# Full attention: tails of six of eight half groups through the score banks, with ScalarE copies and GpSimd arithmetic

## The diff under test

For the first six half groups of a stage the reciprocals' spread (four transposes) and the projection (one product) are no longer written to the ring but to a score bank, where each takes a turn of its own between two units' scores. ScalarE copies the bank to SBUF (adding the output bias where there is one to add). GpSimd then multiplies, and GpSimd adds to the target. The sums stay in the ring. The places are other ones too: the sums come after unit 1 and the spread after unit 3 of the odd pass, the projection after unit 1 of the next even pass. The last two half groups of a stage go as before. The diff also removes what this function held for the causal case, which it isn't called for, and renames; those parts are left out here.

```diff
     for it in range(STEPS - 1):
         h = 2 * it + 3
-        at = [(h, 2), (h, 4), (h, 6)] if units(h) == 8 else [(h, 1), (h, 3), (h + 1, 1)]
-        for where, kind in zip(at, ("sums", "spread", "project")):
+        shared = it < STEPS - 2
+        for where, kind in zip(((h, 1), (h, 3), (h + 1, 1)) if shared else ((h, 2), (h, 4), (h, 6)),
+                               ("sums", "shared spread", "shared project") if shared else ("sums", "spread", "project")):
             tails_at[where].append((kind, it))
 
+    score_uses = [("turn", 0)]
+    for h in range(PASSES):
+        for n in range(UNITS):
+            score_uses.append(("score", h, n))
+            score_uses += [tail for tail in tails_at[h, n] if tail[0].startswith("shared")]
+            if n == TURN_AT and h + 1 < PASSES:
+                score_uses.append(("turn", h + 1))
+    score_use = {use: i for i, use in enumerate(score_uses)}
...
             for kind, it in tails_at[h, n]:
-                use_of[kind, it] = len(kinds)
-                kinds.append(kind)
+                if not kind.startswith("shared"):
+                    use_of[kind, it] = len(kinds)
+                    kinds.append(kind)
...
+            def weigh(it):
+                pool.wait_ge(s.s_read, score_use["shared spread", it] + 1)
+                width = spans[it][2]
+                nc.gpsimd.tensor_tensor(on[:, 0:width], on[:, 0:width], o_sb[:, 0:width], ALU.mult).then_inc(s.on_ready, 1)
+
+            def add_output(it):
+                pool.wait_ge(s.s_read, score_use["shared project", it] + 1)
+                G, first, width = spans[it]
+                to, source = output_of(it, o_sb[:, 0:width])
+                nc.gpsimd.tensor_tensor(to, to, source, ALU.add).then_inc(s.added, 1)
...
+            def shared_spread(it):
+
+                use = score_use["shared spread", it]
+                pe.wait_ge(s.inv_rows_ready, it + 1)
+                pe.wait_ge(s.s_read, use - 1)
+                for q in range(len(blocks(it))):
+                    mm = nc.tensor.transpose(s_ps[:, use % 2, 0, q * 128:(q + 1) * 128],
+                                             inv_rows[:, q * 128:(q + 1) * 128], ident[:])
+                mm.then_inc(s.sc, 1)
+
+            def shared_project(it):
+
+                use = score_use["shared project", it]
+                G, _, width = spans[it]
+                pe.wait_ge(s.on_ready, it + 1)
+                pe.wait_ge(s.s_read, use - 1)
+                nc.tensor.matmul(s_ps[:, use % 2, 0, 0:width], wo[:, G % 4, :], on[:, 0:width], start=True,
+                                 stop=True).then_inc(s.sc, 1)
...
             def copy_output(it):
-                act.wait_ge(s.pv, first_step(it + 1))
-                if it:
+                width = spans[it][2]
+                act.wait_ge(s.pv, UNITS * (it + 1))
+                if it == STEPS - 1:
                     act.wait_ge(s.on_ready, it)
-                nc.scalar.activation(o_sb[:], o_ps[:], ACT.Copy).then_inc(s.o_copied, 1)
+                elif it:
+                    act.wait_ge(s.added, it)
+                nc.scalar.activation(o_sb[:, 0:width], o_ps[:, 0:width], ACT.Copy).then_inc(s.o_copied, 1)
+
+            def take(to, kind, it):
+
+                use, width = score_use[kind, it], spans[it][2]
+                act.wait_ge(s.sc, use + 1)
+                source = s_ps[:, use % 2, 0, 0:width]
+                if bias and to is o_sb and spans[it][0] % 4 == 0:
+                    nc.scalar.activation(to[:, 0:width], source, ACT.Identity, bias=bo[:]).then_inc(s.s_read, 1)
+                else:
+                    nc.scalar.activation(to[:, 0:width], source, ACT.Copy).then_inc(s.s_read, 1)
...
                                          ACT.Exp, scale=SCALE).then_inc(s.s_read, 1)
-                    if n == turn_at(h) and h + 1 < PASSES:
+                    for kind, it in tails_at[h, n]:
+                        if kind == "shared spread":
+                            take(on, kind, it)
+                        elif kind == "shared project":
+                            take(o_sb, kind, it)
+                    if n == TURN_AT and h + 1 < PASSES:
                         rows(h + 1)
```

More of the change, by code:

```diff
@@ L1313, in attention, with blocks @@
     WARM, FILL, SLOTS_OF_PROB = 2, 4, 12
-    STEPS = 2 * GROUPS
+    UNITS = SEQ // 128
+    TURN_AT = UNITS - 2
+    spans = [(G, first, TB) for G in range(GROUPS) for first in range(0, SEQ, TB)]
+    STEPS = len(spans)
     PASSES = 2 * STEPS
[L1317 to L1323, removed]
     def place(h):
         it, pair = divmod(h, 2)
[L1328 to L1349, removed]
-    def maxima_through(h):
[L1353 to L1359, removed]
+        return it, pair, *spans[it]
+    def blocks(it):
+        _, first, width = spans[it]
+        return range(first // 128, (first + width) // 128)
+    all_maxima = [(h, r, q, kh) for h in range(PASSES) for kh in range(SEQ // TB) for q in reversed(blocks(h // 2))
+                  for r in (1, 0)]
+    pass_of = [h for h, _, _, _ in all_maxima]
+    ALL = len(all_maxima)
+    M0 = pass_of.count(0)
+    late_from = min(m for m, (_, _, q, kh) in enumerate(all_maxima) if kh or q >= 4)
+    first_of_group = {min(m for m in range(ALL) if place(pass_of[m])[2] == G): G for G in range(GROUPS)}
+    def maxima_through(h):
+        return sum(pass_of.count(i) for i in range(h + 1))
     last_maximum = {maxima_through(h) - 1: h for h in range(PASSES)}
@@ L1364, in needed @@
     def needed(h):
[L1366 to L1370, removed]
+        return min(maxima_through(min(h, PASSES - 1)) + 2, ALL)
     def issued(h, n):
-        lo, hi, at, share = START, needed(1), n, turn_at(0)
-        if h or n > turn_at(0):
-            before = h if n > turn_at(h) else h - 1
+        lo, hi, at, share = START, needed(1), n, TURN_AT
+        if h or n > TURN_AT:
+            before = h if n > TURN_AT else h - 1
             lo, hi = needed(before + 1), needed(before + 2)
-            share = units(before) - turn_at(before) + (turn_at(before + 1) if before + 1 < PASSES else 2)
-            at = n - turn_at(before) if before == h else n + units(before) - turn_at(before)
+            share = UNITS - TURN_AT + (TURN_AT if before + 1 < PASSES else 2)
+            at = n - TURN_AT if before == h else n + UNITS - TURN_AT
         done = lo + (hi - lo) * at // share
         return min(done - done % 2, ALL)
[L1383 to L1394, removed]
     values_at = collections.defaultdict(list)
     for it in range(STEPS):
-        count = steps(it % 2)
         if it == STEPS - 1:
-            for kt in range(count - 1):
+            for kt in range(UNITS - 1):
                 values_at[2 * it + 1, kt + 1].append((it, kt))
             continue
-        for kt in range(count // 2):
+        for kt in range(UNITS // 2):
             values_at[2 * it + 1, 2 * kt + 1].append((it, kt))
-        apart = min(2, units(2 * it + 2) // (count // 2))
-        for kt in range(count // 2, count):
-            values_at[2 * it + 2, apart * (kt - count // 2)].append((it, kt))
+            values_at[2 * it + 2, 2 * kt].append((it, kt + UNITS // 2))
     tails_at = collections.defaultdict(list)
@@ L1423, in attention @@
     for h in range(PASSES):
-        for n in range(units(h)):
+        for n in range(UNITS):
             for m in range(issued(h, n), issued(h, n + 1)):
@@ L1446, in attention @@
     for h in range(PASSES):
-        for n in range(units(h)):
+        for n in range(UNITS):
             reader_of[h, n], slot_of[h, n] = free.pop(0)
             for it, kt in values_at[h, n]:
-                free += [(first_step(it) + kt + 1, slot_of[2 * it + pair, kt]) for pair in range(2)]
-    diagonals = [(h, n) for h in range(PASSES) for n in range(units(h)) if causal and n // 4 == place(h)[3]]
-    mask_number = {at: i + 1 for i, at in enumerate(diagonals)}
+                free += [(UNITS * it + kt + 1, slot_of[2 * it + pair, kt]) for pair in range(2)]
     if not inter:
@@ L1505, in _, with output_of @@
                 item.landed(sp)
-        CONSTS = 8 if causal else 6
+        CONSTS = 6
+        def output_of(it, source):
+            G, first, width = spans[it]
+            to = target[:, G // 4 * SEQ:(G // 4 + 1) * SEQ]
+            if inter:
+                to = to.rearrange("p (t u) -> p u t", u=16)[:, first // 64:(first + width) // 64, :]
+                return to, source.rearrange("p (u t) -> p u t", t=64)
+            return to[:, first:first + width], source
         @block.gpsimd
@@ L1534, in invert_rows @@
                 pool.wait_ge(s.inv_ready, it + 1)
-                if it:
+                if it > STEPS - 2:
                     pool.wait_ge(s.on_ready, it)
[L1537 to L1546, removed]
+                count = 4 * len(blocks(it))
+                nc.gpsimd.tensor_copy(inv_rows[:, 0:32 * count].rearrange("p (c r) -> p c r", r=32),
```

(122 more changed lines are left out.)

62 lines of the change are left out of this document (28 added, 34 removed).

## What the kernel has to compute

```python
q, k, v = split_heads(x @ W_qkv + b_qkv)             # 16 heads, 1024 tokens, 8 channels each
dots = einsum('bhid,bhjd->bhij', q, k) * 8 ** -0.5
attn = softmax(dots, axis=-1)
out = einsum('bhij,bhjd->bhid', attn, v)
out = merge_heads(out) @ W_out + b_out
```

## Where the time went without the edit

| | |
|---|---|
| time, median of 3 runs | 2149.14 us (2148.05 to 2166.89) |
| the profiled execution | 2147.72 us, span 2146.0 us on the slowest core |
| TensorE busy | 1835.6 us (86%) |
| VectorE busy | 1526.7 us (71%) |
| ScalarE busy | 1141.4 us (53%) |
| GpSimd busy | 249.6 us (12%) |
| exponentials of full attention (ScalarE, L1817), 384 | 384.5 us busy, 1025 ns each; 121.9 us idle before them, 118.5 us of it until scores came |
| copies of the output (ScalarE, L1794), 128x512 | 593 ns each |
| score products (TensorE, L1668), 768 | 396 ns each; 18.8 us idle before them |

### Its profile

The page is one execution under the profiler, slowest core; times in us unless marked ns, Lnnn a source line. Parts: engine busy times, 40 slices in busy tenths (PEclk is TensorE's granted clock), DMA queues, the critical chain, the costliest instruction groups (busy, mean ns, idle before and its releaser), DMA issues. The chain is left out here.

```text
span 2146.0 us, 28532 instructions; the slowest of 8 cores (2130.7 to 2146.0 us)
## 1 busy us (share of the span) xinstructions
PE 1835.6 (86%) x10443; PEld 900.8 (42%) x10443; DVE 1526.7 (71%) x2376; ACT 1141.4 (53%) x1562; POOL 249.6 (12%) x458
## 2 busy tenths in 40 slices
PE   3678888989888888998878998988888888889888
PEld 2454222267442223664545454542222533336445
DVE  5795889567568984677995667658985668736575
ACT  4865677654327775547434442426776325553243
POOL 1010232000000001001221002000000031110000
PEclk7788899999999999999998999998999999999999
DMA  0011710011021000203220121053000251003102
GB/s 13 1 19 31 190 27 16 1 50 30 1 80 26 16 1 1 60 32 76 96 79 19 61 69 54 1 118 53 16 16 1 80 151 38 16 1 111 49 0 85
DMA packets 104651, 95.78 MB, mean 45 GB/s; under 512 B 52368, under 2 KB 75328, under 8 KB 104000
## 3 DMA queue, kind: packets, MB, share of 16 engines
q1 hardware_dynamic: 102944, 92.39, 15.8%
q10 hardware_dynamic: 1568, 1.57, 0.3%
HBM read 80.00 MB, written 13.43 MB: 44 GB/s over the span
## 5 line engine op out<-in xcount | busy, mean ns | idle before, releaser
L1841 DVE TENSOR_REDUCE a_halves<-a_ring 128x1 f32<-128x512 f32 x720 | 449.2, 683 | 52.0 <-PE a_ring L1621 50.9
L1817 ACT ACTIVATE a_prob<-a_s_ps 128x1024 f32<-128x1024 f32 x384 | 384.5, 1025 | 121.9 <-PE a_s_ps L1668 118.5
L1621 PE MATMUL a_ring<-stacks_k,stacks_q 64*128 64x512 bf16 x720 | 232.8, 397 | 34.9 <-DVE a_halves L1841 34.5
L1668 PE MATMUL a_s_ps<-stacks_q,stacks_k 64*128 64x512 bf16 x768 | 229.1, 396 | 18.8 <-ACT stacks_q L1786 12.6
L1689 PE MATMUL a_o_ps<-a_prob,v 128*9 128x512 f32 x1536 | 206.9, 611 | 18.1 <-ACT a_prob L1817 17.8
L1621 PEld LDWEIGHTS a_ring<-stacks_k,stacks_q 64*128 64x128 bf16 x720 | 55.0, 94 | 251.0 <-DVE a_halves L1841 192.3
L955 DVE TENSOR_TENSOR m_held<-m_held,m_wide 128x512 f32<-128x512 f32 x144 | 103.4, 736 | 45.0 <-DMA m_wide<-m_in_dram 44.7
L2362 ACT ACTIVATE a_prob<-a_s_ps 128x1024 f32<-128x1024 f32 (+3 forms) x96 | 74.6, 809 | 67.2 <-PE a_s_ps L2233 67.0
L2383 DVE TENSOR_REDUCE a_halves<-a_ring 128x1 f32<-128x512 f32 (+3 forms) x176 | 87.0, 554 | 19.5 <-PE a_ring L2204 12.2
L785 ACT ACTIVATE m_held_high<-m_held 128x512 fp32r<-128x512 f32 (+1 forms) x95 | 59.7, 630 | 75.3 <-DVE m_held L966 47.6
L966 DVE SCALAR_TENSOR_TENSOR m_held<-C_ps,L_ba,m_wide 128x512 f32<-128x512 f32 x96 | 72.0, 750 | 31.2 <-PE C_ps L694 29.8
(11 more groups left out here) (897 smaller groups left out, 3918.8 us busy)
## 6 DMA issues: line engine op xcount, KB each, us to landing
m_wide<-m_in_dram SPq DMA_DIRECT2D x160, 128.0 KB, 3.0
m_wide<-m_in_dram SPq DMA_DIRECT2D x64, 256.0 KB, 3.2
s_cb<-scan_rows SPq DMA_DIRECT2D x6, 1024.0 KB
s_cb<-scan_rows SPq DMA_DIRECT2D x10, 512.0 KB, 3.4
stacks_q<-heads SPq DMA_DIRECT2D x26, 192.0 KB, 3.7
heads<-part SPq DMA_DIRECT2D x12, 288.0 KB, 3.5
stacks_k<-heads SPq DMA_DIRECT2D x18, 192.0 KB, 4.4
heads<-part SPq DMA_DIRECT2D x24, 96.0 KB, 2.8
```

The lines of the kernel that those rows point to most:

```text
L1621: mm = nc.tensor.matmul(bank_of(m)[:, 0:keys], qs[rows, g, pair, q * 128:(q + 1) * 128], ks[rows, g, pair, kh * TB:kh * TB + keys], start= ...
L1668: mm = nc.tensor.matmul(s_ps[:, use % 2, r, off:TB], ks[rows, g, pair, n * 128:(n + 1) * 128], qs[rows, g, pair, half * TB + off:(half + 1 ...
L1817: nc.scalar.activation(prob[:, slot_of[h, n], :, off:TB], s_ps[:, use % 2, :, off:TB], ACT.Exp, scale=SCALE).then_inc(s.s_read, 1)
L1841: V.reduce_max(halves[:, h % 2, kh, at:at + 1], ring[:, use % 3, 0:keys], AX.X).then_inc(s.ring_read, 1)
```

## Forecast, written ahead of the run

VectorE was taken to set most of the pace in the full attention stages. Gains of 3 us over 18 half groups and 4 us from freed ring banks gave 2149 - 7 = 2142 us, range 2127 to 2157.

## Measured

Change in run time: +2.6%.

The changed kernel takes 2205.14 us (median of 10 runs), the kernel before 2150.03 us in the same comparison. The ratio is 1.0257, with a 95% interval of 1.0218 to 1.0296: 2.6% slower. The likeliest time of the forecast was 2142 us and its range ended at 2157 us. In some runs the cores of one die had a lower granted clock (0.85 instead of 0.92 in one run of the changed kernel) and took longer; such runs count in the medians and not in the ratios.

What follows compares the result with a forecast made beforehand.

Steps and rivals of the forecast that it cites:

- VectorE sets most of the pace: Three full attention stages: VectorE reduces 720 maxima at 683 ns each; one half group lasts 23.83 us.
- 24.7 us leave VectorE: Six half groups per stage, odd passes: multiply (0.68 us) and add (0.69 us) leave VectorE, 18 x 1.37 = 24.7 us.
- ScalarE and GpSimd take the work without cost: ScalarE's 18 x 2 copies, some 21 us, fit its 121.9 us idle before exponentials; GpSimd has six score units to spare.
- The sums behind the first value products stall VectorE 1.0 us longer: Odd pass: sums (1.05 us) right behind the first value products lengthen VectorE's existing 1.10 us stall by about 1.0 us.
- The wait behind the second value products: Odd pass: the spread placed behind the second value products costs some 0.1 us more.
- The projection in the even pass costs 0.1 us: Projection between two scores sharing two banks: the next score waits for an exponential, an estimated 0.1 us lost at VectorE.
- The sum: Per half group 1.37 - 1.0 - 0.1 - 0.1 = 0.17 us gained, 3 us over 18; freed ring banks add 4 us.
- banks of the ring set free: Ring banks the tails no longer hold should give back 0.2 us per half group, 4 us in all.
- The strongest rival named: Score banks: each of 36 insertions holds scores and maxima up 1.0 us net, 36 - 25 = 11 us lost, 2160 us.

## Review

### Why the prediction was wrong

The main cause of the slowdown is TensorE's clock. A stage has eight half groups, of which the change touches six, 18 on each core. In most of these 18 the changed kernel runs for 6.8 us at 1.2 GHz instead of 2.4 GHz, and the half group takes 27.3 us instead of 24.6 us at the full clock. With three products of zeros put on TensorE in each of them, where it waits ahead of the first value products, and nothing else changed, the clock of a stage rose from 0.89 to 0.97 and the kernel took 2163.91 us instead of 2205.14 us: 41 of the 55 us lost. The other 14 us are lost at the full clock: 18 half groups of 24.6 instead of 23.83 us are 13.9 us. The forecast of 2142 us had no term for the clock, and of the terms it had, the projection's new place was too small by a factor of eight. Its steps, one by one:

- *VectorE sets most of the pace.* Before, it was busy for 21.9 of the 23.83 us of a half group. But little followed from taking work off it: in the changed kernel it is busy for 20.4 us of a half group and waits for TensorE the rest. At the full clock a half group takes 24.6 us in the changed kernel, and 24.8 us (in the third stage 25.0 to 25.1 us) where only the three places are new and VectorE keeps its arithmetic. So 0.2 to 0.5 us of the 1.37 us taken from VectorE reached the half group.
- *24.7 us leave VectorE.* Nearly: its busy time in the three stages fell from 477.0 to 454.1 us, by 23 us. In the third stage an add took 1.06 us and not 0.69 us, so that stage had more to give (8.6 us) than the other two (7.4 and 7.0 us).
- *ScalarE and GpSimd take the work without cost.* Right as far as the runs show: with the three new places alone, and neither score banks nor GpSimd in use for the tails, the kernel took 2200.24 us, nearly all of the loss.
- *The sums behind the first value products stall VectorE 1.0 us longer.* At a full clock the wait grew from 1.10 to 1.76 us, 0.66 us more. The wait behind the second value products, where the spread now stands, grew from 0.26 to 0.57 us, 0.3 us more where 0.1 was forecast. The places were right; together the two terms were about right at the full clock (0.97 for 1.1 us), and the first was too large.
- *The projection in the even pass costs 0.1 us.* This is the mis-sized term at the full clock: it cost 0.8 us. TensorE's timeline shows it, by the starts of the value products. First the kernel before, then a half group of the changed kernel at the full clock, then one of the kernel with only the places changed, where the projection goes to the ring:

```profile
1533.56 1.05 PE L1689 MATMUL a_o_ps<-a_prob,v 128*9 128x512 f32 x8
...
1536.03 1.05 PE L1689 MATMUL a_o_ps<-a_prob,v 128*9 128x512 f32 x8
```
```profile
693.13 1.05 PE L1639 MATMUL a_o_ps<-a_prob,v 128*9 128x512 f32 x8 [0.80 <-ACT a_prob L1800]
...
704.43 1.05 PE L1639 MATMUL a_o_ps<-a_prob,v 128*9 128x512 f32 x8
...
705.94 1.12 PE L1680 MATMUL a_s_ps<-a_on,first_f_wo 128*128 128x512 f32 x2
...
707.70 1.05 PE L1639 MATMUL a_o_ps<-a_prob,v 128*9 128x512 f32 x8
```
```profile
273.10 1.05 PE L1689 MATMUL a_o_ps<-a_prob,v 128*9 128x512 f32 x8
...
274.62 1.13 PE L1730 MATMUL a_ring<-a_on,first_f_wo 128*128 128x512 f32 x2
...
276.21 1.05 PE L1689 MATMUL a_o_ps<-a_prob,v 128*9 128x512 f32 x8
```

  From the first value products of a half group to the second ones of its even pass both kernels take 11.30 us (1522.26 to 1533.56 before, 693.13 to 704.43 after): up to there, what the sums cost behind the value products (the next ones start 3.46 instead of 3.07 us later) is won back where the projection no longer stands (3.26 instead of 3.65 us). Then 2.47 us pass to the next value products before, and 3.27 us with the projection between them: 0.80 us more, which is all that a half group at the full clock loses. With the projection in the same place but in the ring it is 3.11 us. So 0.64 us come with the place, and 0.16 us more with the score bank. The forecast had looked for a price in the bank alone, at 0.1 us.
- *The sum.* The forecast had 1.37 us out, 1.2 us back in stalls and 0.2 us for banks of the ring set free, a gain of about 0.4 us for each half group. For the 0.2 us it gave no row, and no run shows them by themselves. At the full clock, busy time on VectorE fell from 21.86 to 20.43 us (1.43 us out), and its idle time rose from 23.83 - 21.86 = 1.97 us to 24.60 - 20.43 = 4.17 us (2.20 us back): a loss of 0.77 us. Even with the falls gone, the 2163.91 us lie above the forecast's range, which ended at 2157 us. The half group of the changed kernel, in the same columns as the stages:

```profile
694.10:718.70 24.60, 21.36 (x162) 5.84 (x158) 20.43 (x35) 19.94 (x23) 4.70 (x11) 1.00 0.14 34
```

- *What was left out.* No term and no rival spoke of the granted clock, though the page before showed it below full in several slices and the timeline showed TensorE waiting 0.62, 0.24 and 0.80 us at the turn of the passes. The strongest rival named was a delay at the score banks of 1.0 us at each insertion, for 2160 us. The time measured is 45 us above that. The failed step is this: full-clock durations were used for a new order of work on TensorE, and the clock was put at nothing, where it cost 41 us.

The longer a fall, the more it costs. One of 3.4 us in the kernel before made a half group 1.3 us longer (25.10 instead of 23.83 us), those of 6.8 us in the changed kernel 2.7 us longer: 0.4 us for each microsecond at the low clock in both. So the changed kernel loses most by how often it falls: in most half groups instead of a few. What decides whether a turn of the passes loses the clock, and for how long, stays open: the turn has the same three waits where it keeps the clock (before, in most half groups) and where it loses it. The sums right behind the value products aren't needed for it, since falls as long and as costly (27.7 instead of 24.5 us) remained, in fewer half groups, when the changed kernel had sums and spread in their old units (2181.53 us).

The Trainium skill, "TensorE: Matmul & The Clock Gate", section "A second HAM failure mode: psum-queue depth-cycling", tells of a kernel that cycles through PSUM banks, whose clock swings between its two levels because TensorE pauses briefly and often between groups of matmuls, at a loss of throughput. The trace agrees as to the swing, 0.50 of the full clock for 6.8 us and 1.00 for 20.5 us in turn, with three pauses of 0.62, 0.24 and 0.80 us ahead of the fall that the timeline shows. That such pauses alone decide it the traces don't show: the kernel before makes the same three and mostly keeps its clock.

### What to carry to other kernels

Before an operation is moved on TensorE, look at the granted clock by stretches and at what the engine waits for ahead of each fall; a new order can cost far more through the clock than through stalls, and durations of the old trace no longer hold then. Where falls sit behind a short wait that can't be avoided, products of zeros in a free bank are a cheap test, and here a cheap cure of most of the loss. And work taken from the engine that sets the pace is worth only what the next engine's order lets through: here 0.2 to 0.5 of 1.37 us. Before an operation gets a new place on TensorE, measure the distance between the blocks on either side of that place in a trace where it doesn't stand there, and allow for most of the operation's own length: the projection, 1.1 us long, made a distance of 2.47 us 0.8 us longer.

### What the runs showed of the hardware that was not expected

- Work that computes nothing made the kernel faster: 54 products of zeros on each core, 0.82 us for three in the timeline, took 41 us off the changed kernel. A half group at a full clock takes 24.6 us with them and without them, so in the trace they cost nothing.
- A low clock can repeat in step with the kernel's own loop. Three half groups in a row took 27.26, 27.20 and 27.30 us, each with a mean clock of 0.88, while in the kernel before the half group with a fall (0.94) was followed by two at 0.99 and 1.00.
- The same add of 128x512 from PSUM took 688 ns on VectorE in the first stage and 1059 ns in the third, where its target is read and written with a stride:

```profile
L1884 DVE TENSOR_TENSOR x<-x,a_ring 128x512 f32<-128x512 f32 x5 | 5.3, 1059 | 4.1 <-PE a_ring L1730 3.8
```
